# Four fewer macros in each of four graph layers, and fourteen scatters moved behind the first layer's loop

### Which function is being tuned?

```python
# layer 0: attention by dst, softmax over ALL edges per head, with a time term
scores = einsum('ehd,ehd->eh', q[dst], k[src]) * scale + time_features @ Wt + bt
out0 = segment_sum(softmax(scores, axis=0)[..., None] * v[src], dst, n)
# layer 1: messages out of 12 edge attributes and y[dst], summed by src
out1 = segment_sum(messages(edge_attr_8, edge_attr_4, y[dst]), src, n)
# layer 2: attention by src, softmax over the edges of each src node
out2 = segment_sum(softmax_by_row(q[src] . k[dst])[..., None] * v[dst], src, n)
# layer 3: weighted sum of neighbours by dst
out3 = segment_sum(edge_weight[:, None] * x[src], dst, n)
x = layernorm(x + ...)            # after each layer
```

### What was edited?

`NM` is bounded by the 100,000 real edges and 25 buckets in place of the 100,352 padded edges and 26 buckets, which gives 220 in place of 224 after rounding up to a multiple of 4; the blank macros behind it are read by the look-ahead only. The loop of layer 0 has 55 turns in place of 56 and still scatters 14 columns in each; the last 14 columns are filled (`last_fill`) and scattered (`written`) behind the loop. The sizes that follow from `NM` (the tables in DRAM, `all_d`, `jmap`, `by_src`) shrink with it.

```diff
-NM = (E_PAD + NB * (ME - 1)) // ME
+NM = (N_EDGES + NT * (ME - 1)) // ME
 U = 4
 NM += -NM % U
+S_COLS = 14
...
-        by_src = sb("by_src", [P, 3, EC + EC // (NM // U)])
+        by_src = sb("by_src", [P, 3, EC])
...
-                if k == "s":
-                    c(V.memset(by_src[:, :, EC:], 0.0))
...
-            per_round = EC // rounds_
+            per_round = S_COLS
...
-            assert per_round * rounds_ == EC and min(size) > 0 and begin[U] == per_round
+            assert per_round * (rounds_ + 1) == EC and min(size) > 0 and begin[U] == per_round
...
+            def last_fill(e):
+                for g in range(1, U):
+                    e.wait_ge(came[g], 16 * (rounds_ + 1))
+                    fill(e, rounds_ * per_round + begin[g], g)
+
             def written(e):
                 for g in range(U):
-                    e.wait_ge(put[g], 16 * size[g] * rounds_)
-
-            return dict(sync=(first_attrs, next_attrs, all_attrs), scalar=(first_fill, next_fill, None),
+                    write(e, rounds_, g)
+                for g in range(U):
+                    e.wait_ge(put[g], 16 * size[g] * (rounds_ + 1))
+
+            return dict(sync=(first_attrs, next_attrs, all_attrs), scalar=(first_fill, next_fill, last_fill),
                         gpsimd=(None, write, written))
...
-    more = EC // (NM // U)
...
-                             ((0, 0), (0, more), (2, 2))),
+                             ((0, 0), (0, 0), (2, 2))),
```

### What does the profiler show before the change?

The page is one execution under the profiler, slowest core; times in us unless marked ns, Lnnn a source line. Parts: engine busy times, 40 slices in busy tenths (PEclk is TensorE's granted clock), DMA queues, the critical chain, the costliest instruction groups (busy, mean ns, idle before and its releaser), DMA issues. The chain is left out here.

```text
span 9036.1 us, 124148 instructions
## 1 busy us (share of the span) xinstructions
PE 6249.3 (69%) x27682; PEld 3822.4 (42%) x27683; DVE 5729.5 (63%) x14736; ACT 2476.3 (27%) x7366; POOL 6125.2 (68%) x5632
## 2 busy tenths in 40 slices
PE   5100077777777775999999778888888887555554
PEld 2000044444444444444444445555555555334433
DVE  7000076666666665888888778888888887322223
ACT  0000044444444442333333223333333333000000
POOL 4777677777777774888888635555555555677772
PEclk8555577777777777999999889999999998777776
DMA  2000043333343342333233533333333344333354
GB/s 88 13 1 1 8 117 104 107 106 106 107 108 108 108 106 60 86 84 85 84 85 85 53 94 105 105 105 105 105 105 106 105 106 92 98 104 104 105 99 50
DMA packets 411759, 790.73 MB, mean 88 GB/s; under 512 B 198754, under 2 KB 228172, under 8 KB 411084
## 3 DMA queue, kind: packets, MB, share of 16 engines
q0 software_dynamic: 283584, 725.19, 31.8%
q1 hardware_dynamic: 128140, 65.15, 2.5%
HBM read 749.73 MB, written 40.22 MB: 87 GB/s over the span
## 5 line engine op out<-in xcount | busy, mean ns | idle before, releaser
L1787 POOL DMA_INDIRECT gat<-y,rec_sb_s x908 | 1218.7, 1342 | 276.5 <-issue 259.4
L1545 DVE TENSOR_REDUCE small<-ps 128x2 f32<-128x1024 f32 x900 | 1091.7, 1222 | 308.1 <-PE ps L1413 266.4
L907 POOL DMA_INDIRECT gat<-kv,rec_sb_d x912 | 988.3, 1084 | 302.1 <-issue 275.2
L1350 POOL DMA_INDIRECT gat<-kv,rec_sb_s x916 | 889.9, 971 | 403.6 <-issue 314.3
L2051 POOL DMA_INDIRECT gat<-x,rec_sb_d x908 | 863.1, 951 | 332.2 <-issue 265.0
L2065 PE MATMUL ps<-gat,oh 128*128 128x256 f32 x1792 | 664.4, 537 | 528.7 <-DMA gat<-x,rec_sb_d 402.5
L495 POOL DMA_INDIRECT rec_s<-wts,rows x784 | 836.5, 1067 | 238.9 <-issue 238.3
L434 POOL DMA_INDIRECT rec_d<-small x784 | 764.9, 976 | 335.2 <-issue 247.2
L1828 PE MATMUL ps<-big,oh 128*128 128x512 f32 x1792 | 960.7, 635 | 0.0
L1360 POOL TENSOR_TENSOR big<-gat,big 128x1024 f32<-128x1024 f32 x225 | 442.6, 1967 | 588.4 <-ACT big L1483 588.4
L989 PE MATMUL ps<-big,oh 128*128 128x264 f32 x1800 | 795.3, 558 | 0.4
(11 more groups left out here) (276 smaller groups left out, 13812.2 us busy)
## 6 DMA issues: line engine op xcount, KB each, us to landing
gat<-kv,rec_sb_s POOLq DMA_INDIRECT x916
gat<-kv,rec_sb_d POOLq DMA_INDIRECT x912
rec_sb_s<-rec_s SPq DMA_DIRECT2D x456, 32.0 KB, 1.8
gat<-y,rec_sb_s POOLq DMA_INDIRECT x908
gat<-x,rec_sb_d POOLq DMA_INDIRECT x908
kv<-big SPq DMA_DIRECT2D x52, 256.0 KB, 2.0
rec_d<-small POOLq DMA_INDIRECT x784
rec_s<-wts,rows POOLq DMA_INDIRECT x784
```

What stands on the lines that cost most here:

```text
L907: e.indirect_dma_start(out=gat[:, m.u, q, :], out_offset=None, in_=table, in_offset=bass.IndirectOffsetOnAxis(ap=r_sb[:, m.u, q, 0:1].bitc ...
L1350: e.indirect_dma_start(out=gat[:, m.u, q, :], out_offset=None, in_=table, in_offset=bass.IndirectOffsetOnAxis(ap=r_sb[:, m.u, q, 0:1].bitc ...
L1545: V.tensor_reduce(mx[:, 2 * pair:2 * pair + 2], psH[pair % 2], AX.X, ALU.max).then_inc(s_hr, 1)
L1787: e.indirect_dma_start(out=rows_y[m.u][:, q, :], out_offset=None, in_=y1, in_offset=bass.IndirectOffsetOnAxis(ap=r_sb[:, m.u, q, 0:1].bitc ...
```

### How long did it take before?

| | before |
|---|---|
| time, median of 3 (us) | 9040.61 (9038.01 to 9045.36) |
| profiled execution: time, span (us) | 9037.91, 9036.1 |
| PE busy | 6249.3 us, 69% |
| DVE busy | 5729.5 us, 63% |
| POOL (GpSimd) busy | 6125.2 us, 68% |
| ACT busy | 2476.3 us, 27% |
| scatters of records by src (line 495) | 784, 1067 ns each |
| gathers of layer 0 (line 907) | 912, 1084 ns each |

### What was expected?

Each layer was taken as a steady loop, the layers following one another behind barriers. Removed macros give 132 us, less 18 us of tail: 9040.6 - 114 = 8927 us, 8 times in 10 between 8908 and 8946.

### What happened to the run time?

The kernel now needs 1.3% less time.

| | before | after |
|---|---|---|
| time, median of 4 (us) | 9039.31 (9034.71 to 9045.36) | 8921.20 (8909.66 to 8924.21) |
| ratio, 95% interval | | 0.9867 [0.9849, 0.9884] |
| profiled execution: time, span (us) | 9037.91, 9036.1 | 8909.66, 8907.9 |

The kernel became 118 us faster by the medians (before has one execution more than in the table ahead of the prediction); by the interval of the ratio it is 105 to 136 us. The two profiled executions differ by 128 us, because the one of after is the fastest of its four.

The account below looks back on a forecast made before the run.

Parts of the forecast that it names:

- four macros (one turn) fewer in every loop: Loops of layers 0 to 3: four macros fewer in each remove 132 us, all of it on the path.
- the pace near the end: Loop ends, where the dropped blank macros lie: 10.0, 6.7, 10.0 and 6.3 us a macro in layers 0 to 3.
- The term of layer 0: Loop of layer 0: four macros fewer at 10.0 us each, from 16 macros in 160 us near the end.
- The tail is exposed in full: Behind layer 0's loop: the last 14 scatters on GpSimd add 14 x (0.98 + 0.30) = 18 us.
- the 10 us allowed for that: Behind layer 0's loop: room for the tail waiting on its fills, up to 10 us later.
- The way to a slower kernel: All loops: moved tiles and other record-table strides lengthen every turn by 2%, 141 us, ending about 9068 us; slower had 0.02.

### Why was the prediction right?

**The main cause: four macros (one turn) fewer in every loop, at the pace that the loops had.** With the smaller count in layers 1 to 3 alone the kernel took 8944.8 us against 9037.05 us before, 92 us less, and their three loops shrank by 26.1, 38.9 and 26.7 us. That is four times 6.5, 9.7 and 6.7 us; the forecast had read 6.7, 10.0 and 6.3 us a macro, 92 us for the three. Layer 0 with its tail gave 25.8 us between the traces of before and after, and 29.8 us by the medians of two kernels that differ in layer 0 (8944.8 - 8915.0), where the forecast had 40 - 18 = 22. The whole change gave 118 us, from 9039.3 to 8921.2, where 114 were forecast; the 4 us between them are within the noise of the medians.

**Reading the pace near the end, not as a mean, was right for layer 3.** The removed macros are blank ones, whose gathers all fetch row 0. The forecast took them at 6.3 us from the last stretch, where the DMA share was 1.00, and not at the 5.0 us of the middle. With the blank records spread over many rows, in a kernel of 220 macros as well, the last macros took 5.0 us at a DMA share of 0.36, and layer 3's loop shrank from 1132.4 to 1109.9 us. So the row is the cause, and the removed macros were the dear ones.

**The term of layer 0 was mis-sized by a few us.** The step took 10.0 us a macro from 16 macros in 160 us near the end; a count over such a short stretch can be one macro off. Before and after, the loop goes at 10.39 us between its 10th and its 190th addition, so four are worth 41.6 us, not 40; up to the last addition layer 0 shrank by 41.8 us. Another 2 us came from the barrier: VectorE goes on 7.4 us after the last scatter's start, before it was 9.2 us; why is open.

**The tail is exposed in full, as forecast.** The fourteen scatters behind the loop were put at 14 x 1.28 = 18 us, because GpSimd already was the last engine in layer 0 (with 0.98 us for one scatter; the last one of before took 0.97, which still gives 18). They run 1.275 us apart and 17.85 us in all; with them taken out of a kernel with 220 macros it took 8897.2 us against 8915.0 us, 17.8 less. ScalarE's last fills were done some 11 us before the scatters that wait for them, so the 10 us allowed for that were not needed.

What the forecast did not say is that these scatters were not hidden inside the loop either. Between 1500 and 3100 us, in the kernels before and after, GpSimd is never idle for more than 0.31 us between two instructions, about the gap that stands before every one of them: its queue paces layer 0. So the change moved the fourteen scatters along the path, and what layer 0 saved is in the main the sixteen gathers of four macros. An estimate from the profile before: 16 x (1.084 + 0.305) = 22.2 us for the gathers, 14 x (1.067 + 0.305 - 1.275) = 1.4 us because the scatters run closer behind the loop, and the 1.8 us of the barrier make 25.4 us, where 25.8 were measured.

**The way to a slower kernel did not come about.** It was that other strides and moved tiles lengthen every turn. With 220 macros but all sizes as before the kernel took 8915.0 us, ratio 0.9865, against 0.9867 with the new sizes: the sizes do nothing that can be measured.

What stays open is the spread of the changed kernel's times, 8909.7 to 8924.2 us, of which only the fastest has a trace.

### What carries over to other kernels?

A count of loop turns that is bounded too generously costs whole turns in every loop that uses it; tighten the bound and price the saved turns by the pace at the loop's end, since padding work may run at another pace than real work. Other work that the removed turns carried does not vanish: if the engine that carries it paces the loop and is the last to end, it costs behind the loop about what it cost inside, and the price is its count times the spacing of its instructions. Two profiled executions can differ by 10 us for reasons outside the change; compare stage by stage, and trust a stage only if several kernels show the same.

### What did the runs show of the hardware?

**Gathers that all name one row are slow.** At the end of layer 3 they hold the DMA share at 0.90 to 1.00 while moving 78 to 79 GB/s; with the rows of the blank records spread it stands at 0.36 and 105 GB/s are moved. By these figures a byte holds the DMA engines (0.90 / 78) / (0.36 / 105) = 3.4 times as long. It costs time only where the transfers set the pace: layer 3 and the stretch behind it gained 25.6 us from spread rows, while layer 1 gained 0.3 us, though its DMA share at the end fell from 0.92 to 0.29. Padding is better spread over the table than set to row 0 in a loop like that of layer 3; the kernel as a whole got no faster by it here (8913.7 us against 8915.0), since layer 0 took as much longer.

**The pace of layer 0 differs by 1% between kernels whose loop is the same** (10.38 to 10.50 us a macro), and the trace shows where the time sits. Lines of the timeline of after, in a steady stretch:

```profile
1704.62 0.97 POOL L494 DMA_INDIRECT rec_s<-wts,rows  x1 [0.30 <-issue]
1705.90 2.00 POOL L913 DMA_INDIRECT gat<-kv,rec_sb_d  x1 [0.30 <-issue]
1708.21 0.99 POOL L913 DMA_INDIRECT gat<-kv,rec_sb_d  x1 [0.30 <-issue]
...
1714.72 0.97 POOL L494 DMA_INDIRECT rec_s<-wts,rows  x1 [0.30 <-issue]
1716.00 1.90 POOL L913 DMA_INDIRECT gat<-kv,rec_sb_d  x1 [0.30 <-issue]
...
1705.84 1.22 DVE L1230 TENSOR_TENSOR big<-gat,big 128x1024 f32<-128x1024 f32 x1
...
1714.69 1.22 DVE L1223 TENSOR_TENSOR big<-ps,gat 128x1024 f32<-128x1024 f32 x1 [2.12 <-DMA gat<-kv,rec_sb_d]
1715.83 1.21 DVE L1230 TENSOR_TENSOR big<-gat,big 128x1024 f32<-128x1024 f32 x1
```

About once in each macro an indirect DMA takes up to 2.0 us on GpSimd in place of 0.97, and it is the one that starts while VectorE forms a product of two SBUF tiles (1705.90 behind 1705.84, 1716.00 behind 1715.83): it lasts longer by about what is left of that product. VectorE's product just before it, which reads one of its inputs from PSUM (line 1223), has no such effect: the scatter at 1714.72 starts inside it and takes 0.97 us. So it is throughout the stretch from 1500 to 3100 us of after: 151 indirect DMAs start within 1.2 us of the start of the product of two SBUF tiles and take 1.69 us in the mean, the others 0.99 us, and all 130 that take over 1.3 us are among the 151; the 140 or so that start inside the product with a PSUM input take 0.97 us.

The Trainium skill, "SBUF — State Buffer", section "SBUF: two separate sides", says that VectorE and GpSimd share a port pair as an exclusive lock, which an operation of VectorE with two SBUF inputs takes only against a GpSimd operation that reads SBUF. The same section of the Trainium skill says that GpSimd can't write the descriptors of its DMAs while VectorE runs an operation in a two-port mode. The trace agrees with such a lock, with 2.00 us beside 0.97; it doesn't show the port itself, and no run took the product away.

The slower pace in the kernel with spread blanks shows at the same place, in its full size. In the same stretch 149 of its 151 DMAs at that place take over 1.3 us, and the mean of the 151 is 1.80 us beside 0.99 for the others. Per macro that is 0.81 x 151 / 152 = 0.80 us of delay, against 0.70 x 151 / 154 = 0.69 us in after: 0.11 us more, which is what its macros are slower by. In after 21 of the 151 start so late in the product that they lose 0.3 us or less, in the other kernel 2. By these traces how far into the product the DMA starts decides how much is lost; what sets that is open.
